# LightGCN scores on one core: loads reordered, column sums by two pairs, work moved between ACT, DVE and POOL

## The chip, the cores and the metric

The kernel runs on one core of one Trainium2 chip. The metric is device time in microseconds (us). The engines are TensorE (PE, with its weight loads as PEld), VectorE (DVE), ScalarE (ACT), GpSimd (POOL) and SyncE (SP, which here only issues transfers).

## What is computed

`R` is 2048 users by 750 items, the embedding has 64 columns, and everything is f32:

```
d_u = (1 + R.sum(axis=1)) ** -0.5 ;  d_i = (1 + R.sum(axis=0)) ** -0.5
fu = d_u[:, None] * user_emb ;  fi = d_i[:, None] * (item_feature_matrix @ feat_w + feat_b)
user_out = (d_u[:, None] * (fu + R @ fi)) @ gcn_w + gcn_b
item_out = (d_i[:, None] * (fi + R.T @ fu)) @ gcn_w + gcn_b
y = user_out @ item_out.T          # 2048 x 750
```

The multiplications by `gcn_w` are made early, on the embeddings and on the feature weights.

## The kernel before

The users form 16 tiles of 128, handled as 8 pairs. Each tile of ratings is 128x750 in SBUF (375 KB). A second, transposed copy `RT` comes in 8 transfers of 768 KB. There are two stages.

**First stage, while the ratings arrive.** SP issues all loads on one queue: tiles 0 and 1, the two halves of `WET` (weights and transposed embeddings), `S` (identity, feature weights, biases), tiles 2 and 3, the features `FT`, tiles 4 to 15, then `spread` and `RT`. For each tile ACT makes a pass over the ratings (L175) whose accumulator is the row sum. For each pair POOL makes degrees from two row sums (L231), then `du`, the inverse root, with a power (L233), then `duEW`, the embedding rows scaled by it (L239). PE multiplies embeddings by weights (`embed`, L362); DVE copies the two results out of PSUM into `EW` (L291). PE adds, for each tile, `duEW` transposed times the ratings into one bank (`aggregate`, L382, 8 instructions a pair). The column sums need a sum over the users: DVE adds the two tiles of a pair (`pair_sum`, L285) and PE adds the result over partitions with a matrix of ones (`column_sums`, L391, 8 instructions). Pairs 0 to 6 go through DVE; tiles 14 and 15 are summed by PE straight from the ratings. The feature weights (L368, L371), copied out by DVE as `FW` (L294), are multiplied with `FT` (L408); DVE makes `XT` of that (L299), which PE transposes (L415).

**The turn.** After the last column sums DVE transposes them (L315) and makes degrees (L318); POOL makes `di` of them with a power (L267). DVE scales the last pair's embeddings (L321). Now PE spreads `di` over the items (`item_scales`, L424) and DVE makes `Z` (L326), which `propagate` needs. DVE also makes `V1`, `V2`, `V3` (L332 to L337) of the aggregate, then `Vs` in two halves (L342), and ACT makes `Vo` (L199).

**Second stage.** `propagate` (L452) multiplies `RT` with `Z` for a group of pairs, on top of the users' own term `Q`, which `users_own` (L436) transposes into the bank. `Q` is the bias times `sdeg` plus `duEW`: for tiles 0 to 3 DVE makes it in four instructions (L312), for the others POOL (`biased`, L251 and L255) after `di`. `score` (L469) multiplies the result with `Vo` and then with `Vs`; ACT (L192) and DVE (L349) move the scores out of PSUM, and SP stores them.

Every engine runs its own list in the order written. PE's list, which the change rewrites, is:

```
            for j in range(2, 6):
                column_sums_of_pair(j)
                aggregate(j)
            column_sums_of_tile(TILES - 2)
            column_sums_of_pair(6)
            column_sums_of_tile(TILES - 1)
            aggregate(6)
            for j in range(2):
                users_own(j)
            aggregate(PAIRS - 1)
            item_scales()
```

Of the kernel before, what the change touches and what calls it, by code (L numbers as in the profile page):

```python
# [6 lines left out]
def lightgcn_scores(  # L7
# [8 lines left out]
):  # L16

# [9 lines left out]
    P = 128  # L27
    USERS, ITEMS = ratings.shape
    H = 64
# [23 lines left out]
    with ExitStack() as ctx:  # L53
# [15 lines left out]
        zeros = sb("zeros", [P, 1], mybir.dt.bfloat16)  # L69
# [36 lines left out]
        s_sdeg, s_bS, s_Q, s_QP = (sem(f"s_{n}") for n in ("sdeg", "bS", "Q", "QP"))  # L106
# [17 lines left out]
        def _(sp):  # L124
# [45 lines left out]
        def _(act):  # L170
            for t in range(TILES):
# [23 lines left out]
            act.wait_ge(s_du, PAIRS)  # L195
# [28 lines left out]
        def _(pool):  # L224
# [3 lines left out]
            def inverse_roots(j):  # L228
                both = slice(2 * j, 2 * j + 2)
                pool.wait_ge(s_rsum, 2 * j + 2)  # L230
                nc.gpsimd.tensor_scalar(rdeg[:, both], rsum[:, both], 1.0, FLOOR, ALU.add, ALU.max).then_inc(s_rdeg, 1)  # L231
                pool.wait_ge(s_rdeg, j + 1)
                nc.gpsimd.tensor_tensor(du[:, both], rdeg[:, both], half_neg[:, 0:2], ALU.pow).then_inc(s_du, 1)  # L233
# [8 lines left out]
            def degrees_scaled(n):  # L242

                tiles = slice(8 * n, 8 * n + 8)
                pool.wait_ge(s_du, 4 * n + 4)
                nc.gpsimd.tensor_tensor(sdeg[:, tiles], rdeg[:, tiles], du[:, tiles], ALU.mult).then_inc(s_sdeg, 1)

            def biased(n, first, k):
# [7 lines left out]
                                        ALU.add).then_inc(s_QP, 1)  # L256
# [12 lines left out]
            pool.wait_ge(s_small, 16)  # L269
            pool.wait_ge(s_sdeg, 1)  # L270
            pool.wait_ge(s_duEW, PAIRS - 1)
            biased(0, 4, 4)
            pool.wait_ge(s_sdeg, 2)
            pool.wait_ge(s_duEW_last, 1)
            biased(1, 8, 8)

        @block.vector
        def _(dve):
# [8 lines left out]

            pair_sum(0)
            for k in range(2):
                dve.wait_ge(s_EW_mm, k + 1)  # L290
                nc.vector.tensor_copy(EW[:, 4 * k:4 * k + 4, :, :],  # L291
                                      PB[B_U[k]][:, :].rearrange("p (j s h) -> p j s h", s=2, h=H)).then_inc(s_EW, 1)
# [11 lines left out]
            for j in range(2, LATE // 2):  # L304
                pair_sum(j)

            dve.wait_ge(s_small, 16)
            dve.wait_ge(s_sdeg, 1)
            dve.wait_ge(s_duEW, 2)

            for t in range(4):
                nc.vector.scalar_tensor_tensor(out=Q[:, t, :], in0=gb_row, scalar=sdeg[:, t:t + 1],  # L312
                                               in1=duEW[:, t, :], op0=ALU.mult, op1=ALU.add).then_inc(s_Q, 1)
# [5 lines left out]
            last = slice(TILES - 2, TILES)  # L319
            dve.wait_ge(s_du, PAIRS)  # L320
# [233 lines left out]
```

## Time and profile before

| | |
|---|---|
| median of 3 runs | 58.28 us (57.74 to 58.33) |
| the profiled execution | 58.13 us, its span 56.0 us |
| mean granted TensorE clock | 0.987 |
| PE busy | 49.7 us (89%) |
| DVE, ACT, POOL busy | 28.5, 28.0, 15.8 us |
| data moved | 19.84 MB, mean 354 GB/s |

The span runs from the first to the last instruction of the core; some 2.1 us of the profiled execution lie outside it. A busy share is a mean over both stages. Times in the rows count from the start of the span.

### The profile page before, as it was taken

How to read it: one execution, taken by the hardware profiler on the slowest of the kernel's cores; microseconds unless marked ns; L12 is line 12 of the kernel's file. 1: busy time of each engine (PE TensorE's matmuls, PEld its weight loads, DVE VectorE, ACT ScalarE, POOL GpSimd, SP SyncE). 2: the span in 40 equal slices, each digit the busy share in tenths (PEclk: the TensorE clock that was granted, in tenths of full speed). 3: DMA queues.
4: the chain of work that ended last, by engine and by line, in shares of the span. 5: the costliest groups of instructions: out<-in, count | busy, mean ns of one | idle time of the engine just before them, and what ended most of it. 6: DMA issues, size and time to landing. Idle time of an engine off the chain costs nothing.

```text
span 56.0 us, 1079 instructions
## 1 busy us (share of the span) xinstructions
PE 49.7 (89%) x403; PEld 27.4 (49%) x403; DVE 28.5 (51%) x42; ACT 28.0 (50%) x57; POOL 15.8 (28%) x35
## 2 busy tenths in 40 slices
PE   3998699999999999999999999999999999996000
PEld 1331698743342334434798465646645774961000
DVE  0005613895999999242299440295009708419100
ACT  4429009389999996540007530494039618439100
POOL 2000602444687668079996000000000000000000
PEclk9999999999999999999999999999999999999995
DMA  0799999999999999999999999987990599598991
GB/s 0 171 404 325 372 384 409 409 409 407 396 394 409 396 414 397 434 421 426 421 426 421 420 414 417 422 352 321 411 394 17 230 403 407 210 403 304 376 372 49
DMA packets 6052, 19.84 MB, mean 354 GB/s; under 512 B 800, under 2 KB 1696, under 8 KB 6048
## 3 DMA queue, kind: packets, MB, share of 16 engines
q1 hardware_dynamic: 5904, 19.59, 88.9%
q10 hardware_dynamic: 144, 0.19, 0.9%
q8 instruction: 3, 0.05, 0.3%
q14 instruction: 1, 0.01, 0.0%
HBM read 13.64 MB, written 6.14 MB: 353 GB/s over the span
## 4 chain that ended last, share of the span: by engine, by line
PE 79%; DMA 8%; DVE 3%; SPq 1%; issue 1%
PE PB L382 20%; PE PB L452 20%; PE PB L469 18%; DMA WET<-weights_emb_T 8%; PE PB L391 7%; PE PB L362 7%; DVE Y L349 3%; PE PB L436 3%; SPq L128 1%; PE PB L424 1%; PE PB L408 1%; PE PB L368 1%; PE PB L415 1%; PE PB L371 0%
## 5 line engine op out<-in xcount | busy, mean ns | idle before, releaser
L175 ACT ACTIVATE Y<-R 128x750 f32<-128x750 f32 x16 | 13.3, 829 | 7.3 <-DMA R<-ratings 6.8
L349 DVE TENSOR_SCALAR Y<-PB,du 128x375 f32<-128x375 f32 x16 | 9.7, 609 | 11.5 <-PE PB L469 11.3
L285 DVE TENSOR_REDUCE Y<-R 128x750 f32<-128x1500 f32 x7 | 11.6, 1708 | 3.9 <-DMA R<-ratings 3.9
L382 PE MATMUL PB<-R,duEW 128*64 128x375 f32 x64 | 11.9, 490 | 0.0
L452 PE MATMUL PB<-RT,Z 128*64 128x128 f32 (+1 forms) x144 | 11.5, 311 | 0.0
L192 ACT ACTIVATE Y<-PB,du 128x375 f32<-128x375 f32 x16 | 9.2, 573 | 3.2 <-PE PB L469 2.5
L452 PEld LDWEIGHTS PB<-RT,Z 128*64 128x64 f32 x144 | 8.5, 137 | 2.0 <-issue 0.3
L186 ACT COPY U<-PB 128x128 f32<-128x128 f32 (+1 forms) x6 | 1.8, 301 | 12.7 <-PE PB L452 12.7
L469 PE MATMUL PB<-Vo,U 64*128 64x375 f32 x32 | 6.8, 501 | 0.0
L469 PE MATMUL PB<-Vs,U 64*128 64x375 f32 x32 | 6.5, 482 | 0.0
L382 PEld LDWEIGHTS PB<-R,duEW 128*64 128x64 f32 x64 | 3.9, 135 | 5.1 <-issue 5.1
L233 POOL TENSOR_TENSOR du<-rdeg,half_neg 128x2 f32<-128x2 f32 x8 | 5.7, 709 | 0.7
L355 PE MATMUL PB<-zeros 128*128 128x512 bf16 x10 | 4.4, 631 | 0.9 <-DVE zeros L279 0.9
L231 POOL TENSOR_SCALAR rdeg<-rsum 128x2 f32<-128x2 f32 x8 | 1.7, 217 | 10.5 <-ACT Y L175 10.5
L362 PE MATMUL PB<-WET 128*128 128x128 f32 x16 | 3.8, 429 | 0.8 <-DMA WET<-weights_emb_T 0.8
L362 PEld LDWEIGHTS PB<-WET 128*128 128x128 f32 x16 | 3.5, 330 | 1.6 <-DMA WET<-weights_emb_T 1.6
L469 PEld LDWEIGHTS PB<-Vs,U 64*128 64x128 f32 x32 | 3.0, 187 | 1.9 <-issue 0.2
L469 PEld LDWEIGHTS PB<-Vo,U 64*128 64x128 f32 x32 | 2.8, 185 | 2.1 <-issue 1.1
L391 PE MATMUL PB<-Y,ones 128*32 128x192 f32 x56 | 3.8, 338 | 0.0
L239 POOL TENSOR_TENSOR duEW<-EW,du 128x128 f32<-128x128 f32 x7 | 2.9, 409 | 2.7 <-DVE EW L291 2.2
L175 ACT ACTIVATION_READ_ACCUMULATOR Y<-R 128x1 f32 x16 | 3.0, 186 | 0.0
L355 PEld LDWEIGHTS PB<-zeros 128*128 128x128 bf16 x10 | 1.3, 142 | 3.1 <-issue 2.2
(41 smaller groups left out, 26.4 us busy)
## 6 DMA issues: line engine op xcount, KB each, us to landing
RT<-ratings_T SPq DMA_DIRECT2D x8, 768.0 KB, 17.0
R<-ratings SPq DMA_DIRECT2D x16, 375.0 KB, 8.3
scores<-Y SPq DMA_DIRECT2D x6, 750.0 KB, 4.4
scores<-Y SPq DMA_DIRECT2D x5, 187.5 KB, 3.4
FT<-item_feat_T SPq DMA_DIRECT2D x1, 375.0 KB, 6.4
scores<-Y SPq DMA_DIRECT2D x1, 375.0 KB, 2.4
WET<-weights_emb_T SPq DMA_DIRECT2D x1, 320.0 KB, 4.4
WET<-weights_emb_T SPq DMA_DIRECT2D x1, 256.0 KB, 4.6
```

Source lines behind the costliest of these rows:

```text
L175: nc.scalar.activation(Y[:, t % 8 * ITEMS:(t % 8 + 1) * ITEMS], R[:, t, :], ACT.Identity, accum_out=rsum[:, t:t + 1]).then_inc(s_rsum, 1)
L192: nc.scalar.activation(scores_out(j, x, 0), PB[SLOTS[n % 3][0]][:, 0:HALF], ACT.Copy, scale=du[:, 2 * j:2 * j + 1]).then_inc(s_Y[0], 1)
L233: nc.gpsimd.tensor_tensor(du[:, both], rdeg[:, both], half_neg[:, 0:2], ALU.pow).then_inc(s_du, 1)
L239: nc.gpsimd.tensor_tensor(duEW[:, both, :], EW[:, j, :, :], du[:, both].unsqueeze(2) .to_broadcast([P, 2, H]), ALU.mult).then_inc(s_duEW, 1)
L285: nc.vector.reduce_sum(part(j), R[:, 2 * j:2 * j + 2, :].rearrange("p t i -> p i t"), AX.X).then_inc(s_part, 1)
L349: nc.vector.tensor_scalar(scores_out(j, x, 1), PB[SLOTS[n % 3][1]][:, 0:HALF], du[:, 2 * j + 1:2 * j + 2], None, ALU.mult).then_inc(s_Y[1], 1)
L355: nc.tensor.matmul(PB[B_XT][:, 0:columns], zeros[:, :].to_broadcast([P, P]), zeros[:, :].to_broadcast([P, columns]), start=True, stop=True)
L362: last = nc.tensor.matmul(PB[B_U[k]][:, P * n:P * n + P], ET[:, 4 * k + n, :], WD, start=True, stop=True, skip_group_check=True)
L382: last = nc.tensor.matmul(PB[B_G][H * b:H * b + H, 0:HALF], duEW[:, t, :], R[:, t, b * HALF:(b + 1) * HALF], start=(t == 0), stop=(t == TI ...
L391: last = nc.tensor.matmul(PB[B_CS][ONE * a:ONE * a + ONE, 0:CH * ONE], ones[:, :], chunks[:, :, STEP * a:STEP * a + ONE], start=first, sto ...
L452: last = nc.tensor.matmul(bank[H * s:H * s + H, at:at + k * P], Z[:, c, :], RT[:, first:first + k, c, s, :], start=False, stop=(c == CH - ...
L469: nc.tensor.matmul(PB[SLOTS[n % 3][s]][:, 0:HALF], U[rows, j, :], (Vs if x else Vo)[rows, :], start=True, stop=True).then_inc(s_S[s], 1)
```

## The change

The loads come in a new order: the first half of `WET` before tile 1, the second behind it, `S` behind tile 3, `FT` behind tile 5. ACT instead of DVE copies the embeddings out of PSUM (`embedded`), after the row sums of tiles 1 and 3. DVE adds the sums of two pairs into one (`added`) three times, so that PE makes three column sums for pairs 0 to 5 instead of six. `Q` of tiles 0 to 3 is made by POOL (`biased(0, 0, 4)`) after the third pair, and DVE's four instructions go. The last two tiles get `du`, `duEW` and their aggregate each by itself. The dummy products at the start were ten of 512 columns in bf16 and become two of 512 and one of 256 columns in f32. The feature bias is multiplied in one product instead of two. PE's list has a new order.

```diff
-        zeros = sb("zeros", [P, 1], mybir.dt.bfloat16)
+        zeros = sb("zeros", [P, 1])
...
             load(0)
+            sp.dma_start(WET[:, 0:half], weights_emb_T[:, 0:half]).then_inc(s_ET[0], 16)
             load(1)
-            sp.dma_start(WET[:, 0:half], weights_emb_T[:, 0:half]).then_inc(s_ET[0], 16)
             sp.dma_start(WET[:, half:], weights_emb_T[:, half:]).then_inc(s_ET[1], 16)
-            sp.dma_start(S[:, :], small).then_inc(s_small, 16)
             load(2)
             load(3)
+            sp.dma_start(S[:, :], small).then_inc(s_small, 16)
+            load(4)
+            load(5)
             sp.dma_start(FT[:, :], item_feat_T).then_inc(s_feat, 16)
-            for t in range(4, TILES):
+            for t in range(6, TILES):
                 load(t)
...
+            def embedded(k):
+                act.wait_ge(s_EW_mm, k + 1)
+                nc.scalar.copy(EW[:, 4 * k:4 * k + 4, :, :],
+                               PB[B_U[k]][:, :].rearrange("p (j s h) -> p j s h", s=2, h=H)).then_inc(s_EW, 1)
+
+            row_sums(0)
+            row_sums(1)
+            embedded(0)
+            row_sums(2)
+            row_sums(3)
+            embedded(1)
+            for t in range(4, TILES):
+                row_sums(t)
...
-            for j in range(4):
-                inverse_roots(j)
+            for j in range(3):
+                inverse_roots(j, 2 * j, 2)
                 scaled(j)
-            degrees_scaled(0)
-            for j in range(4, PAIRS - 1):
-                inverse_roots(j)
+            degrees_scaled(0, 4, 2)
...
+            biased(0, 0, 4)
+            for j in range(3, PAIRS - 1):
+                inverse_roots(j, 2 * j, 2)
                 scaled(j)
-            inverse_roots(PAIRS - 1)
+            inverse_roots(PAIRS - 1, TILES - 2, 1)
+            inverse_roots(PAIRS, TILES - 1, 1)
             pool.wait_ge(s_cdeg, 1)
             nc.gpsimd.tensor_tensor(di[:, :], cdeg[:, :], half_neg[:, 0:CH], ALU.pow).then_inc(s_di, 1)
-            degrees_scaled(1)
+            degrees_scaled(4, 12, PAIRS + 1)
...
-            biased(0, 4, 4)
+            biased(1, 4, 4)
...
+            biased(2, 8, 8)
...
+            def added(n):
+                dve.wait_ge(s_part, 2 * n + 2)
+                nc.vector.tensor_tensor(part(2 * n), part(2 * n), part(2 * n + 1), ALU.add).then_inc(s_quad, 1)
+
             pair_sum(0)
-            (the copies of EW, L291)
+            pair_sum(1)
             (the copy of FW, L294)
-            pair_sum(1)
+            added(0)
+            pair_sum(2)
             (XT, L299)
-            for j in range(2, LATE // 2):
-                pair_sum(j)
-            (Q of tiles 0 to 3, L312)
+            pair_sum(3)
+            added(1)
+            pair_sum(4)
+            pair_sum(5)
+            added(2)
+            pair_sum(6)
+            scaled_last(0)
             (csum, L315; cdeg, L318)
-            (duEW of the last pair, L321)
+            scaled_last(1)
...
-            for _ in range(10):
-                warm(4 * P)
+            warm(4 * P)
+            warm(4 * P)
+            warm(2 * P)
             embed(0)
             embed(1)
+            aggregate(0)
             feature_weights()
+            aggregate(1)
+            features()
+            aggregate(2)
             pe.wait_ge(s_ones, 1)
-            column_sums_of_pair(0)
-            aggregate(0)
-            features()
-            column_sums_of_pair(1)
-            aggregate(1)
+            column_sums_of_two_pairs(0)
             features_by_item()
-            for j in range(2, 6):
-                column_sums_of_pair(j)
-                aggregate(j)
+            for j in range(2):
+                users_own(j)
+            aggregate(3)
+            aggregate(4)
+            column_sums_of_two_pairs(1)
+            aggregate(5)
+            column_sums_of_two_pairs(2)
             column_sums_of_tile(TILES - 2)
             column_sums_of_pair(6)
             column_sums_of_tile(TILES - 1)
             aggregate(6)
-            for j in range(2):
-                users_own(j)
-            aggregate(PAIRS - 1)
+            aggregate_tile(TILES - 2)
+            aggregate_tile(TILES - 1)
             item_scales()
```

The lines in parentheses name statements that are in the listing above. `scaled_last(n)` waits for `du` of its tile and scales that tile's 64 columns.

## Rows read from the trace of the kernel before

**Rows 1.** The chain that ended last, in order of time: start us, us, what

```profile
...
6.12 3.75 PE PB L362 x16
9.87 0.53 PE PB L368 x2
...
23.06 1.14 PE PB L391 x24
24.20 1.41 PE PB L382 x8
...
25.97 1.41 PE PB L382 x8
27.39 0.64 PE PB L424 x12
...
30.65 1.46 PE PB L469 x8
...
```

**Rows 2.** DVE in order of time: start us, busy us, line, what, count

```profile
...
13.17 0.62 DVE L299 TENSOR_SCALAR XT<-PB,FW 128x384 f32<-128x384 f32 x1 [0.67 <-PE PB L408]
13.70 8.20 DVE L285 TENSOR_REDUCE Y<-R 128x750 f32<-128x1500 f32 x5
...
28.66 0.55 DVE L335 TENSOR_TENSOR V<-PB,V 128x375 f32<-128x375 f32 x1
...
29.82 1.08 DVE L342 TENSOR_SCALAR Vs<-V,S 64x375 f32<-64x375 f32 x2
...
```

**Rows 3.** ACT in order of time, the row sums of three tiles

```profile
...
9.43 0.83 ACT L175 ACTIVATE Y<-R 128x750 f32<-128x750 f32 x1
...
20.93 0.83 ACT L175 ACTIVATE Y<-R 128x750 f32<-128x750 f32 x1
...
23.04 0.83 ACT L175 ACTIVATE Y<-R 128x750 f32<-128x750 f32 x1 [1.19 <-DMA R<-ratings]
...
```

**Rows 4.** POOL in order of time, from the eighth row sum on

```profile
...
15.24 0.22 POOL L231 TENSOR_SCALAR rdeg<-rsum 128x2 f32<-128x2 f32 x1 [0.44 <-ACT Y L175]
...
20.16 0.40 POOL L239 TENSOR_TENSOR duEW<-EW,du 128x128 f32<-128x128 f32 x1
...
24.05 0.22 POOL L231 TENSOR_SCALAR rdeg<-rsum 128x2 f32<-128x2 f32 x1 [1.50 <-ACT Y L175]
24.35 0.71 POOL L233 TENSOR_TENSOR du<-rdeg,half_neg 128x2 f32<-128x2 f32 x1
25.03 1.32 POOL L267 TENSOR_TENSOR di<-cdeg,half_neg 128x6 f32<-128x6 f32 x1
...
27.17 0.73 POOL L255 TENSOR_TENSOR Q<-bS,duEW 128x256 f32<-128x256 f32 x1
...
28.98 1.28 POOL L255 TENSOR_TENSOR Q<-bS,duEW 128x512 f32<-128x512 f32 x1
```

**Rows 5.** PE in order of time, the dummy products at the start

```profile
...
0.91 4.45 PE L355 MATMUL PB<-zeros 128*128 128x512 bf16 x10 [0.91 <-DVE zeros L279]
...
```

**Rows 6.** Groups by line and form, PSUM copies: busy us, mean ns

```profile
...
L291 DVE COPY EW<-PB 128x512 f32<-128x512 f32 x2 | 1.4, 692 | 2.7 <-PE PB L362 2.7
...
L186 ACT COPY U<-PB 128x256 f32<-128x256 f32 x2 | 0.7, 372 | 5.1 <-PE PB L452 5.1
...
```

**Rows 7.** DVE and POOL beside each other: duration ns min/median/max

```profile
...
L312 DVE SCALAR_TENSOR_TENSOR Q<-S,sdeg,duEW x4: 272/278/421, 21.8 to 22.5; 128x64 f32<-128x64 f32 x4
...
L239 POOL TENSOR_TENSOR duEW<-EW,du x7: 399/399/467, 9.0 to 22.1; 128x128 f32<-128x128 f32 x7
...
L342 DVE TENSOR_SCALAR Vs<-V,S x2: 413/526/640, 29.8 to 30.5; 64x375 f32<-64x375 f32 x2
...
```

**Rows 8.** The page's granted TensorE clock in 40 slices, in tenths

```profile
...
PEclk9999999999999999999999999999999999999995
...
```

**Rows 9.** Weight loads of 128x128 f32: count, duration ns min/median/max, starts

```profile
...
L362 PEld LDWEIGHTS PB<-WET x16: 287/333/333, 6.1 to 9.2; 128*128 128x128 f32 x16
...
L436 PEld LDWEIGHTS PB<-S,Q x8: 137/139/143, 25.5 to 47.5; 128*128 128x128 f32 x8
...
```

More of the change, by code:

```diff
@@ L105, in lightgcn_scores @@
         s_rsum, s_rdeg, s_du, s_duEW = (sem(f"s_{n}") for n in ("rsum", "rdeg", "du", "duEW"))
-        s_sdeg, s_bS, s_Q, s_QP = (sem(f"s_{n}") for n in ("sdeg", "bS", "Q", "QP"))
+        s_sdeg, s_bS, s_Q = (sem(f"s_{n}") for n in ("sdeg", "bS", "Q"))
+        s_quad = sem("s_quad")
         s_part, s_cs_mm, s_csum, s_cdeg = (sem(f"s_{n}") for n in ("part", "cs_mm", "csum", "cdeg"))
@@ L170, in _, with row_sums @@
         def _(act):
-            for t in range(TILES):
+            def row_sums(t):
                 act.wait_ge(s_R[t], 16)
@@ L226, in _, with inverse_roots @@
             pool.wait_ge(s_half, 1)
[L228 to L233, printed above, removed]
+            def inverse_roots(n, first, k):
+                tiles = slice(first, first + k)
+                pool.wait_ge(s_rsum, first + k)
+                nc.gpsimd.tensor_scalar(rdeg[:, tiles], rsum[:, tiles], 1.0, FLOOR,
+                                        ALU.add, ALU.max).then_inc(s_rdeg, 1)
+                pool.wait_ge(s_rdeg, n + 1)
+                nc.gpsimd.tensor_tensor(du[:, tiles], rdeg[:, tiles], half_neg[:, 0:k], ALU.pow).then_inc(s_du, 1)
             def scaled(j):
@@ L240, in scaled, with degrees_scaled @@
                                         .to_broadcast([P, 2, H]), ALU.mult).then_inc(s_duEW, 1)
-            def degrees_scaled(n):
-                tiles = slice(8 * n, 8 * n + 8)
-                pool.wait_ge(s_du, 4 * n + 4)
+            def degrees_scaled(first, k, parts):
+                tiles = slice(first, first + k)
+                pool.wait_ge(s_du, parts)
                 nc.gpsimd.tensor_tensor(sdeg[:, tiles], rdeg[:, tiles], du[:, tiles], ALU.mult).then_inc(s_sdeg, 1)
@@ L302, in _, with scaled_last @@
                                     FW[:, H:H + 1], None, ALU.add).then_inc(s_X, 1)
-            for j in range(2, LATE // 2):
-                pair_sum(j)
[L307 to L313, printed above, removed]
+            pair_sum(3)
[4 more added lines that the diff above has]
+            pair_sum(6)
+            def scaled_last(n):
+                t = TILES - 2 + n
+                dve.wait_ge(s_du, PAIRS + n)
+                dve.wait_ge(s_EW, 2)
+                nc.vector.tensor_scalar(duEW[:, t, :], EW[:, PAIRS - 1, n, :], du[:, t:t + 1], None,
+                                        ALU.mult).then_inc(s_duEW_last, 1)
+            scaled_last(0)
             dve.wait_ge(s_cs_mm, 1)
@@ L318, in _ @@
             nc.vector.tensor_scalar(cdeg[:, :], csum[:, :, 0], 1.0, FLOOR, ALU.add, ALU.max).then_inc(s_cdeg, 1)
-            last = slice(TILES - 2, TILES)
-            dve.wait_ge(s_du, PAIRS)
-            nc.vector.tensor_tensor(duEW[:, last, :], EW[:, PAIRS - 1, :, :], du[:, last].unsqueeze(2)
-                                    .to_broadcast([P, 2, H]), ALU.mult).then_inc(s_duEW_last, 1)
+            scaled_last(1)
             dve.wait_ge(s_di, 1)
@@ L394, in column_sums, with column_sums_of_two_pairs @@
                     last.then_inc(s_cs_mm, 1)
+            def column_sums_of_two_pairs(n):
+                pe.wait_ge(s_quad, n + 1)
+                column_sums(part(2 * n), first=(n == 0))
             def column_sums_of_pair(j):
                 pe.wait_ge(s_part, j + 1)
-                column_sums(part(j), first=(j == 0))
+                column_sums(part(j))
             def column_sums_of_tile(t):
```

54 lines of the change are left out of this document (23 added, 31 removed).

## Prediction

> **What bounds the kernel now.** I read the chain of waits first. From 6.12 us on it is TensorE without a break: the embedding products start when their weights have landed, and each piece begins where the one before ended, up to the item scales at 27.39 and the scores behind them [rows 1]. What lies behind 27.39 the change leaves as it is, so the gain is the time by which the item scales start earlier, as long as the second stage can follow. Next I read the other engines in order of time, to see who comes next when PE gets lighter. There are three.
>
> - DVE adds five pairs in 8.20 us without idling, 1.64 each [rows 2].
> - The last tile: ACT had waited 1.19 us for its landing and begins its sum at 23.04; behind it POOL goes through degree, power and `di`, done at 25.03 + 1.32 = 26.35 [rows 3, 4]. PE comes to the item scales 1.04 us later. More than about 1 us is not to be had here unless this chain moves too.
> - POOL hands over `duEW` of the sixth pair at 20.16 + 0.40 = 20.56 [rows 4].
>
> **The change, part by part.**
>
> *PE.* Three of nine column sums go. Three cost 1.14 in a row [rows 1], so 0.38 each and 1.14 off. The transposes of `Q` for pairs 0 and 1, which fill 24.20 + 1.41 = 25.61 to 25.97, move ahead of the fourth aggregate, where PE will wait for `duEW` anyway: 0.36 off the tail. The second bias product I count as nothing. From the sixth aggregate on the new list is aggregate (1.41), four column sums (1.52), two aggregates (2.82). Started at 20.56 it ends at 26.31.
>
> *Start.* The dummy products take 4.45 us in bf16 [rows 5]. In f32 a product of 128 columns is two instructions, 16 in 3.75 us [rows 1], so 0.47 for 128 columns and 4.7 for the new 1280. They end near 5.5 instead of 5.36. The first half of `WET` now passes tile 1 and lands before that; the embedding runs from about 5.5 to 9.3 instead of 9.87. Tile 1 waits behind it by about a microsecond, and ACT with it, which nobody feels as PE is in the embedding. `S` now has the same bytes ahead of it as tile 3 had, so it lands near 9.4 [rows 3]. PE then does the first aggregate (1.41), and the feature weights (0.53 and a little [rows 1]): DVE is past `FW` at about 11.4.
>
> *DVE.* It loses two copies of 0.69 [rows 6] and the four instructions of `Q`, and gains three additions of 750 columns. The trace has none. From below: 750 columns at the pace of the pair sums, 1.64 for 1500, is 0.82; from above: twice the 0.55 of an addition of 375, 1.10 [rows 2]. I take 0.9, nearer to the lower end as a fixed part is paid once. From 11.4 on DVE has 3 x 0.9 + 5 x 1.64 + 0.53 (`XT`, 13.70 - 13.17) = 11.43 us of work and ends pair 6 at 22.8, where before it ended at 21.90. Its slack is therefore spent: PE needs that sum, and behind it come two column sums and 2.82 of aggregates, so 22.8 + 0.76 + 2.82 = 26.4. The two small scalings of the last tiles wait for single powers; behind them on DVE is only the transposition of the column sums, and `di` has until 24.9 for that.
>
> *ACT.* Two copies of 512 columns: between 0.37 (256 columns) and DVE's 0.69 [rows 6], I take 0.6. The first stands ahead of tile 2's sum and waits for the first embedding, near 7.4; the second is ready when asked for. They lie where ACT waits for loads. If this cover fails, ACT still has 1.19 us at the end [rows 3] before tile 15 is touched; only beyond that would they cost their 1.2.
>
> *POOL.* Degrees, bias and `Q` of four tiles: from `di` (26.35) to the end of the same work of four tiles (27.17 + 0.73 = 27.90) it took 1.55 [rows 4]. It goes ahead of pair 3. Pair 2 is some 0.9 earlier, since its loads now pass `FT`, and POOL idles 0.44 of each pair [rows 4]; what is left of 1.55, some 0.2, is made up by pair 4. At the end the pair of powers becomes two single ones. A power of 2 columns takes 0.71 and one of 6 takes 1.32, 0.15 a column, so 0.56 (bounds 0.4 and 0.71). Tile 14's runs before tile 15 is summed. `di` then ends at 24.05 + 0.30 + 0.56 + 1.32 = 26.2.
>
> *Sum.* Three ends close together: 26.2 (`di`), 26.3 (PE behind POOL), 26.4 (PE behind DVE). They meet each other, too. DVE's `Q` instructions beside a POOL operation took up to 421 ns for 272, and POOL's multiplication up to 467 for 399; the first `Vs` beside POOL's `Q` took 640 for 413 [rows 7]. Two operands in SBUF are what the additions have. I take 0.1 each for the three, 0.3, between nothing and the case below: 26.7, a gain of 27.39 - 26.7 = 0.7.
>
> The second stage can follow that far and little further. PE wants `Vs` one score half behind 30.65, at 31.38; it was done at 29.82 + 1.08 = 30.90 [rows 1, 2]. But `Vs` waited for POOL's long `Q` (28.98 to 30.26), by 0.23, so until about 30.05 [rows 4, 7], and that moves only by 0.15, with `di`. New: 29.9 + 0.41 + 0.44 = 30.75, against 31.38 - 0.7 = 30.68. So 0.7 is about what gets through. Against the profiled execution: 58.13 - 0.7 = **57.4 us**. The profiled execution lies 0.15 below the median, inside the three runs, and I make no more of it.
>
> What the additions beside POOL cost decides the sign. The Trainium skill ("SBUF — State Buffer", section "SBUF: two separate sides") says that DVE instructions with two SBUF inputs and POOL's operations share a port pair under an exclusive lock, so that whoever comes second waits for the whole instruction. The rows agree that there is a wait, of 0.07 to 0.23 us; for an operation as long as these additions no row shows it.
>
> **Rivals.**
>
> *A, the additions and POOL shut each other out (slower).* Each addition waits for a whole power, 0.71, or POOL for a whole addition, which then delays the next one. For it: the lengthened rows above; POOL is busy for over half of this stretch. Against it: the lengthening seen is small. Price: 3 x 0.71 = 2.1 on DVE, pair 6 at 24.9, item scales at 24.9 + 3.58 = 28.5, 1.1 later than now: 59.2. It decides from a delay of 1.0 on (27.39 - 3.58 = 23.8 against 22.8); half of it gives no change. By the skill's rule taken at its word this is the case. Chance 0.12.
>
> *B, the low clock lasts longer (no change).* The granted clock reads full in nearly all slices [rows 8]. Yet a weight load of 128 columns takes 333 ns in the embedding and 139 later [rows 9]: up to about 10 us the durations are those of 1.2 GHz, then of 2.4, after dummy products, a short gap and the embedding. The new list has gaps between the first aggregates. If two of them ran at 1.2 GHz, 2.8 us more less the waits of 1.3 between them, DVE would be past `FW` 1.5 later: 22.8 + 1.5 + 3.58 = 27.9, 58.6. Half of it: 57.9. With smaller meetings on DVE and a later last tile I give everything that ends within 1% 0.27.
>
> *C, the meetings cost nothing.* Then `di` decides, 26.2, and `Vs` slips in ahead of POOL: 1.2 less, 56.9. Chance 0.11, included in faster below.
>
> *D, the change does nothing:* that needs the last tile to land a microsecond later, after the same bytes in another order; included in the 0.27.
>
> **How the numbers follow.** My own case, a gain between 0.45 and 1.0, has 0.5; with C it makes 0.61 for below 57.7, which is 1% under the median of 58.28 (1% is about what a measurement can tell from none). Within 1%: 0.27. Slower by over 1%, above 58.9: A, 0.12. The range of 8 in 10 goes from C, 56.8, to a gain of nothing with the spread of the runs, 58.3.
>
> **What would show it.** Right: the item scales starting near 26.7, ahead of 27.39; pair 6's sum ending by 23.2; additions of 0.9; `Vs` just ahead of its score. Wrong: additions of 1.5 or more, or powers of 1.5, that show A; weight loads of 290 to 333 ns behind the embedding, that show B; a last row sum later than 23.04.

## The result, and the profile after

The changed kernel is slower: median 59.19 us against 58.12 of the kernel before, 20 runs each, ratio 1.0117 [1.0079, 1.0154]. The ratios here leave disturbed executions out, which the medians contain. The profiled execution took 58.91 us, its span is 56.7 us; before it was 58.13 and 56.0. I had forecast 57.4.

The chain of waits of the changed kernel, in order of time (start us, us, what); L405 is the aggregate, L419 the column sums, L456 the item scales, L498 the scores:

```profile
16.88 1.01 POOL duEW L259
...
18.28 0.72 POOL du L253
...
19.07 0.41 POOL duEW L259
...
19.52 1.48 PE PB L405 x8
21.00 0.47 PE PB L419 x8
21.47 1.41 PE PB L405 x8
22.89 1.53 PE PB L419 x32
24.41 2.67 PE PB L405 x16
27.09 0.66 PE PB L456 x12
...
29.53 1.20 DVE Vs L370
...
30.76 0.42 DVE Vs L370
...
31.23 0.90 PE PB L498 x4
32.13 0.37 PE PB L465 x2
```

The item scales start at 27.09, 0.30 ahead of [rows 1], not 0.7. Then the chain leaves TensorE for `Vs`, whose first half takes 1.20; the scores end at 32.13, where before the pieces of [rows 1] ended at 30.65 + 1.46 = 32.11. From here on both kernels run alike, up to DVE's last evictions (start, busy, line, what), first of the kernel before, then of the changed one:

```profile
50.20 1.87 DVE L349 TENSOR_SCALAR Y<-PB,du 128x375 f32<-128x375 f32 x3 [1.94 <-PE PB L469]
```

```profile
50.22 1.87 DVE L377 TENSOR_SCALAR Y<-PB,du 128x375 f32<-128x375 f32 x3 [1.94 <-PE PB L498]
```

The last ends at 52.09 (before 52.07). So nothing was gained or lost by then. The loss is behind it, where SP waits for the last stores to land. SP's waits (line, what it waited for: us in total, times, longest), in the same order:

```profile
SPq L53 <- DMA scores<-Y: 2.9, 1, 2.9
```

```profile
SPq L54 <- DMA scores<-Y: 3.6, 1, 3.6
```

In the trace's landing events the last store arrives 3.56 us behind the last eviction before (55.63) and 4.26 after (56.35). The sum: 0.30 gained up to the item scales, 0.32 lost from there to the last eviction, 0.70 lost behind it, 0.06 outside the span: 0.78, from 58.13 to 58.91.

What lies among these stores shows in the DMA table. The section on queues counts packets, MB and share of 16 engines; here 47.9 to 49.5 us of the changed kernel:

```profile
q1 hardware_dynamic: 78, 0.41, 63.2%
q8 instruction: 1, 0.02, 4.0%
```

and 43.0 to 44.8 us of the kernel before:

```profile
q1 hardware_dynamic: 50, 0.30, 42.1%
q8 instruction: 1, 0.02, 3.3%
```

Each run has three such transfers of instructions on queue 8, 16 KB that keep one of the 16 DMA engines for about 1 us (4.0% of 16 engines in 1.6 us is 1.0). They start at 20.88, 31.20 and 43.59 before and at 23.34, 33.80 and 48.16 after. TensorE's list has 806 rows (products and weight loads) before and 746 after; the third transfer starts when 658 of them have started before, and 688 after. The third fell where hardly any stores were under way; with 60 rows fewer it comes 4.6 us later, while the last stores are issued. SP in order of time (start, us, line, what, count), the two stores issued from 48.2 us on, before and after:

```profile
48.21 1.35 SPq L154 DMA_DIRECT2D scores<-Y  x2
```

```profile
48.23 2.13 SPq L158 DMA_DIRECT2D scores<-Y  x2
```

SP takes 0.78 longer over the same two issues, beside the transfer. The last store is issued only 0.07 later all the same (52.34 for 52.27), so SP's longer issue is a mark of the transfer and not the path to the end. The path runs over one DMA engine. Windows of the end (the last two numbers are the DMA share and GB/s), before and after:

```profile
55.00:55.50 0.50, 0.00 (x0) 0.00 (x0) 0.00 (x0) 0.00 (x0) 0.00 (x0) 0.50 0.00 0
```

```profile
55.00:55.50 0.50, 0.00 (x0) 0.00 (x0) 0.00 (x0) 0.00 (x0) 0.00 (x0) 0.88 0.06 21
```

One engine of 16 is a share of 0.06. In the trace's packets all 16 are done by 54.93 before; in the changed kernel fewer than four are left from 54.91 on, and the last goes on to 55.66, 0.73 later. That it is the engine which carried the transfer the trace doesn't name.

### The profile page after: what moved, and what is told of

Same layout as the page of the kernel before. It is cut to its first block, busy times and chain, and to the rows that moved or that the text cites. A ratio compares the mean times of both kernels' runs of the same rounds, so it can differ in the third digit from the quotient of the medians.

```text
span 56.7 us, 1025 instructions
## 1 busy us (share of the span) xinstructions
PE 46.2 (82%) x373; PEld 25.8 (45%) x373; DVE 29.8 (52%) x40; ACT 29.0 (51%) x59; POOL 19.5 (34%) x39
## 2 busy tenths in 40 slices
DMA packets 6052, 19.84 MB, mean 350 GB/s; under 512 B 800, under 2 KB 1696, under 8 KB 6048
## 4 chain that ended last, share of the span: by engine, by line
PE 48%; DVE 9%; POOL 8%; issue 2%; POOLq 0%
PE PB L498 16%; PE PB L481 15%; PE PB L405 10%; PE PB L419 4%; DVE Y L377 3%; DVE Vs L370 3%; POOL du L253 3%; POOL duEW L259 3%; PE PB L465 2%; POOL Q L275 1%; PE PB L456 1%; POOL bS L271 1%; DVE V L363 1%; DVE V L365 1%; DVE V L360 1%
## 5 line engine op out<-in xcount | busy, mean ns | idle before, releaser
L405 PE MATMUL PB<-R,duEW 128*64 128x375 f32 x64 | 11.6, 487 | 2.8 <-POOL duEW L259 2.7
L405 PEld LDWEIGHTS PB<-R,duEW 128*64 128x64 f32 x64 | 4.1, 135 | 8.0 <-POOL duEW L259 4.6
L498 PE MATMUL PB<-Vo,U 64*128 64x375 f32 x32 | 6.8, 501 | 0.0
L498 PE MATMUL PB<-Vs,U 64*128 64x375 f32 x32 | 6.6, 488 | 0.0
L253 POOL TENSOR_TENSOR du<-rdeg,half_neg 128x2 f32<-128x2 f32 (+1 forms) x9 | 6.1, 675 | 0.8
L250 POOL TENSOR_SCALAR rdeg<-rsum 128x2 f32<-128x2 f32 (+1 forms) x9 | 2.6, 289 | 8.8 <-ACT Y L179 8.3
L383 PE MATMUL PB<-zeros 128*128 128x512 f32 (+1 forms) x6 | 4.0, 830 | 0.9 <-DVE zeros L302 0.9
L259 POOL TENSOR_TENSOR duEW<-EW,du 128x128 f32<-128x128 f32 x7 | 3.9, 561 | 0.5
L498 PEld LDWEIGHTS PB<-Vs,U 64*128 64x128 f32 x32 | 2.9, 186 | 2.3 <-DVE Vs L370 0.6
L498 PEld LDWEIGHTS PB<-Vo,U 64*128 64x128 f32 x32 | 2.7, 185 | 2.1 <-issue 1.1
L390 PE MATMUL PB<-WET 128*128 128x128 f32 x16 | 2.3, 284 | 1.4 <-DMA WET<-weights_emb_T 1.4
L383 PEld LDWEIGHTS PB<-zeros 128*128 128x128 f32 x6 | 1.7, 304 | 2.8 <-issue 1.9
L314 DVE TENSOR_TENSOR Y<-Y 128x750 f32<-128x750 f32 x3 | 2.8, 936 | 0.1
L275 POOL TENSOR_TENSOR Q<-bS,duEW 128x256 f32<-128x256 f32 (+1 forms) x3 | 2.7, 908 | 0.2
```

The costliest lines, as they stand in the source:

```text
L253: nc.gpsimd.tensor_tensor(du[:, tiles], rdeg[:, tiles], half_neg[:, 0:k], ALU.pow).then_inc(s_du, 1)
L259: nc.gpsimd.tensor_tensor(duEW[:, both, :], EW[:, j, :, :], du[:, both].unsqueeze(2) .to_broadcast([P, 2, H]), ALU.mult).then_inc(s_duEW, 1)
L275: nc.gpsimd.tensor_tensor(Q[:, tiles, :], bS[:, tiles, :], duEW[:, tiles, :], ALU.add).then_inc(s_Q, 1)
L314: nc.vector.tensor_tensor(part(2 * n), part(2 * n), part(2 * n + 1), ALU.add).then_inc(s_quad, 1)
L383: nc.tensor.matmul(PB[B_XT][:, 0:columns], zeros[:, :].to_broadcast([P, P]), zeros[:, :].to_broadcast([P, columns]), start=True, stop=True)
L405: last = nc.tensor.matmul(PB[B_G][H * b:H * b + H, 0:HALF], duEW[:, t, :], R[:, t, b * HALF:(b + 1) * HALF], start=(t == 0), stop=(t == TI ...
```

## The experiments

The rivals: **the instruction transfer** delays the last stores; **`Vs`** waits for POOL's long `Q` and so eats what the first stage gained; **the additions** stall POOL or DVE in the first stage; **the low clock** returns in gaps of TensorE. Ratios are against the kernel before on the same chip (its median there 57.7 to 58.2). "Tail" is the time from the end of the last eviction to the last landing in the profiled execution.

**e1_pad: the transfer moved, with 64 more rows on TensorE.** In two gaps of its list 16 one-column f32 products are put.

```diff
+            def pad(count):
+                for _ in range(count):
+                    nc.tensor.matmul(PB[6][0:ONE, 0:1], zeros[:, :].to_broadcast([P, ONE]),
+                                     zeros[:, :], start=True, stop=True)
             feature_weights()
+            pad(8)
             aggregate(1)
...
                 users_own(j)
+            pad(8)
             aggregate(3)
```

> The changed kernel with sixteen one-column dummy products more on TensorE, 64 instructions, put into two gaps where it waits for POOL; they change no result. In the changed kernel the last eviction ends where it did before (52.1 us), and the last store lands 0.7 later; the third 16 KB instruction transfer starts at 48.16 instead of 43.59. Theory 1 (that transfer holds up one DMA engine just ahead of the last stores): the transfer moves back to 43 to 44, into the stretch without stores, the last store lands within 3.6 us of the last eviction's end, and the time falls by 0.5 to 0.8 to 58.1 to 58.4, even with the kernel before. Rival (the later landing has another cause, in the stores or in chance): 58.8 to 59.2 as the changed kernel. Rival 2 (POOL and DVE in the first stage are the whole loss): no change either.

Measured: 1.0055 [1.0005, 1.0105], median 58.55. The tail is 3.56, as before the change, and SP's issue of the two stores takes 1.36 again. By the ratios half of the loss is gone with nothing but useless work added, though the two intervals overlap. The profiled execution itself was a long one (60.33), and it shows the fourth rival. Its windows of 1 us (span and length, busy share of PE, PEld, DVE, ACT, POOL, then the granted clock, DMA share, GB/s):

```profile
13.00:14.00 1.00, 1.00 (x6) 0.45 (x8) 1.00 (x1) 0.00 (x0) 0.83 (x2) 0.72 1.06 411
14.00:15.00 1.00, 1.00 (x6) 0.39 (x4) 0.32 (x1) 0.96 (x3) 0.79 (x4) 0.50 1.01 399
15.00:16.00 1.00, 1.00 (x6) 0.47 (x4) 0.00 (x0) 0.99 (x3) 0.92 (x2) 0.50 1.02 393
```

The clock falls to 0.50, the 1.2 GHz level, after TensorE had idled for 0.96 us between the embeddings and for 0.33 and 0.82 ahead of the first two aggregates:

```profile
13.00 2.37 PE L405 MATMUL PB<-R,duEW 128*64 128x375 f32 x8 [0.82 <-POOL duEW L259]
```

This aggregate takes 2.37 for 1.41, and the item scales come 2 us later. Of 20 executions of the changed kernel five took 60.5 to 60.9 us at a mean granted clock of 0.956 to 0.968, the others at most 59.4 at 0.975 and more. Of the 23 of the kernel before on this chip none took over 58.4; on the chip of e12_q_dve one took 59.14 at 0.954. e11_changed, the changed kernel profiled once more, shows the same fall, to 0.50 from 13 to 15 us. Idling alone doesn't bring it: the changed kernel's first profile idles for 1.41, 0.15 and 1.42 at the same places, and its granted clock reads 1.00 up to 20 us.

**e2_hold: POOL waits with the long `Q` until `Vs` is made.**

```diff
             pool.wait_ge(s_duEW_last, 2)
+            pool.wait_ge(s_Vs, 2)
             biased(2, 8, 8)
```

> The changed kernel, with POOL's last bias and Q (tiles 8 to 15) held back until both halves of Vs are written. Theory 2 (the first Vs took 1.20 us beside POOL's Q, 0.41 by itself, and TensorE waited for it): both Vs take 0.41 to 0.45 each, the first product with Vs starts at about 30.8 instead of 31.23, the last eviction ends 0.4 to 0.5 earlier, and the time falls by 0.4 to about 58.5; it stays above the kernel before, as the third instruction transfer still falls among the last stores. Rival (TensorE is held by its own products there): Vs shorter, last eviction within 0.1 of 52.1, time unchanged.

Measured: 1.0134 [1.0091, 1.0177], median 58.54: no gain in time. The mechanism is right all the same. DVE in order of time, both halves of `Vs`:

```profile
29.75 0.85 DVE L371 TENSOR_SCALAR Vs<-V,S 64x375 f32<-64x375 f32 x2
```

They take 0.85 together for 1.62, and its chain passes from propagate to the scores without a break:

```profile
27.31 0.64 PE PB L457 x12
27.95 2.62 PE PB L482 x48
30.57 1.46 PE PB L499 x8
32.03 0.37 PE PB L466 x2
```

From the item scales to the last eviction it takes 24.69 instead of 25.00. But its item scales came at 27.31 in that execution, 0.22 later than in the changed kernel, the last eviction at 52.00, and the tail, 4.34, was still the long one.

**e3_pad_hold: both.**

> Both edits: the sixteen dummy products, and POOL's last Q held back until Vs is written. Theories 1 and 2 together: last eviction at 51.6 to 51.7, last store within 3.6 us of it, time 57.6 to 57.9, 0.3 to 0.5 under the kernel before; that is what the first stage gained (item scales at 27.09 instead of 27.39) and a little more. If only one of the two is a cause, 58.1 to 58.5; if neither, 58.9.

Measured: 1.0060 [1.0024, 1.0095], median 58.11. Last eviction at 51.58, tail 3.68. Against e2_hold on the same chip the pad gives 0.43 us, with intervals that just overlap. Not all of it need be the tail: between the two profiles the tail is 0.66 shorter, but the item scales also start 0.45 earlier, at 26.86, and the pad's part in that isn't known. This profile took 57.77 and its last eviction comes 0.49 ahead of that of the kernel before; the timed executions are still 0.6% behind, and no trace shows where.

**e4_pairs: no additions; TensorE makes six column sums of pairs again.**

```diff
-            added(0)
...
-            column_sums_of_two_pairs(0)
+            column_sums_of_pair(0)
+            column_sums_of_pair(1)
```

> The changed kernel without the three additions: six column sums of pairs again, in the places of the three. Theory 3 (each addition makes POOL wait, 0.5 to 0.6 us beside it): POOL's scalings take 0.40 and its degrees 0.22 all along, di ends 0.6 to 0.8 earlier than 26.49, DVE ends pair 6 by 22.2 instead of 23.49; TensorE has 24 products of 192 columns in place of 12, some 1.1 us more, so the item scales start at 27.1 to 27.4, and the time is that of the changed kernel within 0.4, less if the instruction transfers, moved by 24 products, fall better. Rival (the waits come from the order of POOL's list, not from the additions): scalings of 0.9 to 1.0 remain, di at 26.5, item scales at 27.5 or later.

Measured: 1.0111 [1.0059, 1.0163], median 58.22. It shows what the additions do, and to whom. POOL's scalings by groups, 8 to 24 us (busy us, mean ns, idle before), first here and then in the changed kernel (9 to 24 us, without the first pair):

```profile
L259 POOL TENSOR_TENSOR duEW<-EW,du 128x128 f32<-128x128 f32 x7 | 2.8, 399 | 0.5
```

```profile
L259 POOL TENSOR_TENSOR duEW<-EW,du 128x128 f32<-128x128 f32 x6 | 3.5, 588 | 0.5
```

The two engines of the changed kernel in order of time (start, busy, line, what), DVE and then POOL:

```profile
11.03 0.93 DVE L314 TENSOR_TENSOR Y<-Y 128x750 f32<-128x750 f32 x1
...
16.70 0.94 DVE L314 TENSOR_TENSOR Y<-Y 128x750 f32<-128x750 f32 x1
...
20.92 0.94 DVE L314 TENSOR_TENSOR Y<-Y 128x750 f32<-128x750 f32 x1
21.78 1.71 DVE L308 TENSOR_REDUCE Y<-R 128x750 f32<-128x1500 f32 x1
```

```profile
14.99 0.72 POOL L275 TENSOR_TENSOR Q<-bS,duEW 128x256 f32<-128x256 f32 x1
...
16.88 1.01 POOL L259 TENSOR_TENSOR duEW<-EW,du 128x128 f32<-128x128 f32 x1
...
20.64 0.40 POOL L259 TENSOR_TENSOR duEW<-EW,du 128x128 f32<-128x128 f32 x1
21.21 0.73 POOL L250 TENSOR_SCALAR rdeg<-rsum 128x2 f32<-128x2 f32 x1 [0.17 <-ACT Y L179]
...
25.16 1.33 POOL L292 TENSOR_TENSOR di<-cdeg,half_neg 128x6 f32<-128x6 f32 x1
...
29.24 1.27 POOL L275 TENSOR_TENSOR Q<-bS,duEW 128x512 f32<-128x512 f32 x1
```

Each POOL operation that starts inside an addition ends 0.08 to 0.25 us behind it: 17.89 after 17.64, 21.94 after 21.86, and 12.21 after 11.96. They grow by 0.52, 0.61 and 0.51 us; the additions do not grow here. In other runs they do where they start inside a scaling of POOL, up to 1.11 (at 19.84 in e12_q_dve). A power that starts inside an addition doubles, here in e9_list, beside an addition from 16.14 to 17.08:

```profile
16.21 1.43 POOL L251 TENSOR_TENSOR du<-rdeg,half_neg 128x2 f32<-128x2 f32 x1
```

In e4_pairs, without the additions, the fifth pair's scaling ends at 18.81 (19.47 in the changed kernel) and the fifth aggregate starts at 18.86 for 19.52:

```profile
18.41 0.41 POOL duEW L259
...
18.86 1.48 PE PB L397 x8
```

Yet two column sums more stand behind it, and the item scales start at 27.03. The tail is 3.40, its third transfer at 43.70. The profiled execution took 58.03, but the kernel before takes 57.74 in the median on this chip, and that 1.1% I can't assign.

**e5_four: on top of e3_pad_hold, one DVE reduction over four tiles instead of two sums and an addition.**

```diff
-            pair_sum(0)
-            pair_sum(1)
-            added(0)
+                nc.vector.reduce_sum(part(2 * n), R[:, 4 * n:4 * n + 4, :].rearrange("p t i -> p i t"),
+                                     AX.X).then_inc(s_quad, 1)
```

> On top of e3 (dummy products of one column, POOL's last Q held back): DVE adds four tiles in one reduction, three times, in place of two pair sums and an addition; the rest of DVE's list is as before. One source in SBUF instead of two, 3000 columns at the pace of the pair sums, 3.2 to 3.3 us, against 4.2. Theory 3 (the additions hold up POOL and, through POOL and the longer DVE list, the last pair sum and the aggregates): POOL's scalings take 0.40 throughout, pair 6 is summed by 23.2 (23.49 in the changed kernel), the item scales start at 26.4 to 26.7, and the time is 0.3 to 0.5 below that of e3, so 0.3 to 0.6% under the kernel before, where e3 was 0.6% over it. Rival (the first stage is bound by the landing of the tiles or by POOL's list even without the waits): the item scales at 27.0 or later, time as e3.

Measured: 1.1200 [1.1128, 1.1271]. DVE's groups in it:

```profile
L315 DVE TENSOR_REDUCE Y<-R 128x750 f32<-128x3000 f32 x3 | 16.0, 5358 | 0.0
```

5.36 us for 3000 elements, 1.8 ns each, where a pair's 1500 take 1.71, 1.1 ns each. DVE became the bound; on the additions this says nothing.

**e6_fill: e2_hold with TensorE's gaps filled by 8 products of 256 columns and 8 of one.**

> On top of the changed kernel with POOL's last Q held back: eight dummy products of 256 columns and eight of one column in three gaps of TensorE (between the two embeddings, behind the feature weights, ahead of the fourth aggregate), 64 instructions as in e3; they change no result. In the profiled execution of e1 the granted clock fell to 0.50 from 13 to 17 us, after three idle stretches of 0.3 to 1.0 us, two products' times doubled and everything behind was 2.2 us later. Theory 4 (idle stretches in the first stage let the clock fall in some executions): no execution over 59.3, the median near the fastest, 57.6 to 58.0. Rival (the clock falls for a cause outside the list): executions of 59.4 and more as often as in e1 and e3, 3 or 4 of 12.

Measured: 1.0161 [1.0110, 1.0212], median 58.47. The slowest of its 6 executions took 58.98 and the granted clock was 1.0 throughout the profiled one. But e2_hold, the same without the filling, had none over 58.74 in 6 either, so that the low clock comes from the gaps is not shown. And the filling costs: the item scales start at 27.70, for 27.31 in e2_hold. **e7_four_fill**, the same filling on e5_four:

> e5 and e6 together: one reduction over four tiles, the gaps of TensorE filled, POOL's last Q held back, the third instruction transfer at 43 to 44. All theories together: item scales at 26.4 to 26.7, last eviction at 51.2 to 51.5, the last store within 3.6 us of it, time 0.5 to 1.0% under the kernel before, and no execution over 59.3. If the first stage is bound elsewhere: as e6.

Measured: 1.1290 [1.1189, 1.1391]; four-tile reductions bound it too.

**e8_loads: e3_pad_hold with the loads in the order of before.**

> e3 with the loads in the order of the kernel before (tile 1 ahead of both halves of WET, then S, tiles 2 and 3, FT). Theory: the order is worth little, since TensorE waits later for POOL and DVE anyway: the embedding starts near 6.1 instead of 5.3, tile 1 is summed at 5.6 instead of 6.9, the item scales start within 0.3 of e3's, time within 0.3 of e3. Rival (the order makes or breaks the start): over 0.5 either way.

Measured: 1.0135 [1.0074, 1.0195], median 58.94; the low clock was in its profile from 14 to 18 us. By itself the load order decides nothing that these runs can tell.

**e9_list: the lists mended.** Loads in the old order; `FW` on DVE ahead of pair 1 and `XT` ahead of pair 2; the feature weights ahead of the first aggregate; POOL's `Q` behind pair 1; the hold of e2_hold; three products of 256 columns and 13 of one in the gaps.

```diff
             embed(1)
-            aggregate(0)
             feature_weights()
-            aggregate(1)
+            aggregate(0)
             features()
-            aggregate(2)
+            fill(2)
+            aggregate(1)
+            features_by_item()
...
+            fill(1)
+            pad(13)
+            aggregate(2)
```

> The changed kernel with its parts kept (additions, copies by ACT, Q of the first tiles on POOL, single scalings of the last tiles) and its lists mended: loads in the order before, feature weights ahead of the first aggregate, FW copied by DVE ahead of pair 1, XT made ahead of pair 2, POOL's Q of tiles 0 to 3 behind pair 1 instead of pair 2, POOL's last Q held back until Vs is written; three dummy products of 256 columns and thirteen of one column fill TensorE's gaps and put the third instruction transfer back to about 43.6. Theory (DVE, which ended pair 6 at 23.49, and POOL's backlog held TensorE's last aggregates; the transfer and Vs took the rest): pair 6 ends by 22.9, item scales at 26.4 to 26.8, last eviction at 51.2 to 51.6, last store within 3.7 us, 0.5 to 1.2% under the kernel before. Rival (additions and POOL's Q cost by themselves what they save, wherever they stand): item scales at 27.1 or later, even with the kernel before or 0.6% over it as e3.

**e10_list_nopad: e9_list without the 13 one-column products. e11_changed: the changed kernel beside both.**

> As e9 without the thirteen one-column products (52 instructions less). Theory 1: the third instruction transfer moves to 47 to 48, the last store lands 4.1 to 4.4 us behind the last eviction instead of 3.4 to 3.7, and the time is 0.5 to 0.8 over e9; the last eviction stays within 0.2 of e9's. Rival: no difference to e9 within 0.2.

> The changed kernel itself, beside e9 and e10 on the same chip: 1.0 to 1.3% over the kernel before, third instruction transfer at about 48, last store 4.2 us or more behind the last eviction, the first Vs 1.0 to 1.3 us. If it is not, the landing of the stores varies by itself and theory 1 has to go.

Measured on one chip: e9_list 1.0011 [0.9960, 1.0062], median 58.22; e10_list_nopad 1.0063 [1.0010, 1.0115], 58.63; e11_changed 1.0152 [1.0076, 1.0229], 59.14. The mended list brings the whole loss back and no more. Without the 13 products SP's issue is the same 1.38 and the tail 0.18 longer; the third transfer, at 45.81, lies among the stores, and at the end a few DMA engines go on for 0.58 us after the rest, for 0.17 in e9_list. That this is the 0.4 us of the medians isn't shown: e10's profile is the shorter of the two, and the intervals overlap. What holds e9_list now is the last loads. ACT in order of time, its wait for tile 14:

```profile
22.41 0.83 ACT L177 ACTIVATE Y<-R 128x750 f32<-128x750 f32 x1 [1.38 <-DMA R<-ratings]
```

Its first transfer started at 19.92, among the loads. Of the 16 parts in which a tile lands, 15 of tile 14 were there at 21.02 and the last at 22.39. The kernel before has the same: its first transfer starts at 20.88, 15 parts of tile 15 land by 21.86 and the last at 23.02, and that is ACT's wait of 1.19 in [rows 3]. A last part 1.1 to 1.6 us behind the fifteenth is in the five profiles with the first transfer by 20.88 and in e3_pad_hold (21.28); in the eleven others (21.00 to 23.46) it is 0.7 at most. In the changed kernel, with the first at 23.34, all of tile 15 was there at 22.10, and ACT summed it at 22.12 without a wait.

**e12_q_dve: e9_list with `Q` of tiles 0 to 3 on DVE again, behind pair 6. e14_q_dve_nopad: the same without the 13 products.**

```diff
-            biased(0, 0, 4)
...
+            for t in range(4):
+                nc.vector.scalar_tensor_tensor(out=Q[:, t, :], in0=gb_row, scalar=sdeg[:, t:t + 1],
+                                               in1=duEW[:, t, :], op0=ALU.mult, op1=ALU.add).then_inc(s_QD, 1)
             scaled_last(0)
```

> e9 with Q of tiles 0 to 3 made by DVE again, in four instructions behind pair 6, and transposed by TensorE behind the last aggregate; POOL's 1.5 us go. If POOL's Q is what keeps the scalings late: the sixth pair's duEW is there by 20.7 instead of 21.56, the item scales start at 26.4 to 26.7, the time is 0.3 to 0.6 below e9, 0.4 to 1% under the kernel before. If the additions do it: duEW of the sixth pair stays at 21.2 or later, the item scales at 27.0 or later, the time as e9.

> e12 without its thirteen one-column products. If the transfers decide: the first at 21.5 to 23, no tile but perhaps the last late, pair 6 summed by 22.6, item scales at 26.2 to 26.6, last eviction at 50.9 to 51.4; the third at 45 to 47, last store 3.9 to 4.3 behind the last eviction; time 0.2 to 0.7 below the kernel before. If the first stage is bound by something else: item scales at 27.0 or later, time 0.3 to 0.6 over the kernel before.

Measured: 1.0074 [1.0036, 1.0112] and 1.0090 [1.0043, 1.0138]. POOL was free early, the sixth pair scaled at 20.16 instead of 21.56 in e9_list, and still nothing was gained: tile 13 kept ACT waiting for 1.61 us (first transfer at 18.93), the seventh scaling ended at 23.62, and the item scales started at 27.22. e12_q_dve is also the run that doesn't fit: third transfer at 43.70, SP's issue 1.36, and a tail of 4.14; one of the 16 parts of its last store landed 0.5 us behind the other 15. Its page and that of e14_q_dve_nopad have what the other pages lack, a second 8 KB transfer of instructions, on queue 14:

```profile
q14 instruction: 2, 0.02, 0.1%
```

It starts at 54.52 here and at 54.42 in e14_q_dve_nopad, among the last stores. In e14_q_dve_nopad the third transfer is at 48.19 besides, the issue 2.10 and the tail 4.16, and two parts of the last store are 0.5 late. So the late part of e12_q_dve may well be that transfer's, but no run takes it away. The pad doesn't show in these two times.

**e13_list_pairs: e9_list without the additions and the pad.**

> e9 without the three additions (six column sums of pairs in place of three), and without the thirteen one-column products, so that the instructions are about as many; POOL's Q stays behind pair 1. If the additions keep POOL late: powers of 0.71 and scalings of 0.40 throughout, the sixth pair's duEW by 20.7, but 1.1 us more of column sums on TensorE: item scales at 26.8 to 27.3, time within 0.3 of e9. If POOL's Q does it: duEW at 21.2 or later, item scales at 27.6 or later, time 0.5 over e9.

Measured: 1.0028 [0.9979, 1.0077], median 58.31, tail 3.52. POOL's scalings took 0.40 and its powers 0.70 throughout and the seventh pair was scaled at 22.19 (23.13 in e9_list): without the additions POOL is free, with them TensorE is lighter, and the time is the same.

**e15_dummies: the kernel before with the new dummy products only.**

```diff
-            for _ in range(10):
-                warm(4 * P)
+            warm(4 * P)
+            warm(4 * P)
+            warm(2 * P)
```

> The kernel before with one part of the change: two f32 dummy products of 512 columns and one of 256 in place of ten of 512 in bf16 (8 instructions less). If TensorE's first 10 us are on its path: the embedding takes 2.0 instead of 3.75 where the clock is up by then, the aggregates follow POOL's scalings, and the item scales start 0.4 to 0.9 earlier, time 0.3 to 0.8 lower. If not: within 0.2 of the kernel before.

Measured: 1.0010 [0.9962, 1.0058]. They are worth nothing either way. No version beats the kernel before.

**The transfer in all runs.** Profiled executions, us:

| kernel | third transfer starts | ahead of the last eviction's end | SP's issue of the two stores | tail |
|---|---|---|---|---|
| before | 43.59 | 8.5 | 1.35 | 3.56 |
| changed | 48.16 | 3.9 | 2.13 | 4.26 |
| e11_changed | 49.53 | 4.0 | 1.95 | 3.95 |
| e2_hold | 48.02 | 4.0 | 2.33 | 4.34 |
| e14_q_dve_nopad | 48.19 | 3.8 | 2.10 | 4.16 |
| e10_list_nopad | 45.81 | 5.8 | 1.38 | 3.98 |
| e12_q_dve | 43.70 | 8.4 | 1.36 | 4.14 |
| e1_pad | 45.98 | 8.3 | 1.36 | 3.56 |
| e3_pad_hold | 43.28 | 8.3 | 1.36 | 3.68 |
| e4_pairs | 43.70 | 8.3 | 1.38 | 3.40 |
| e5_four | 52.98 | 8.3 | 1.37 | 3.64 |
| e6_fill | 44.15 | 8.2 | 1.36 | 3.74 |
| e7_four_fill | 50.34 | 8.4 | 1.38 | 3.37 |
| e8_loads | 45.09 | 8.3 | 1.36 | 3.46 |
| e9_list | 43.63 | 8.3 | 1.38 | 3.80 |
| e13_list_pairs | 44.19 | 8.3 | 1.37 | 3.52 |
| e15_dummies | 43.84 | 8.3 | 1.36 | 3.44 |

In the four executions with the transfer about 4 us ahead SP's issue takes 1.95 to 2.33, in the thirteen others 1.35 to 1.38 without exception. The mark is there in the others too, one store earlier. Where the transfer comes 8.2 to 8.5 us ahead it lies beside the issue of the fifth 750 KB store, near 44.5 in the kernel before, which takes 0.70 to 0.99 in all twelve and 0.33 in the five others. The longest of the six issues of this kind, before and after (min, median and max in ns):

```profile
L147 SPq DMA_DIRECT2D scores<-Y x6: 332/338/721, 32.9 to 47.7; - x6
```

```profile
L151 SPq DMA_DIRECT2D scores<-Y x6: 332/333/348, 32.9 to 47.7; - x6
```

The tails go along, 3.95 to 4.34 against 3.37 to 3.80, but for e10_list_nopad and e12_q_dve. In the packets these two look like the four: in all six a few DMA engines, at most three, go on for 0.58 to 0.95 us after the rest, in the eleven others for 0.04 to 0.30. In e10_list_nopad the third transfer lies among the stores, and e12_q_dve has the transfer on queue 14.

## Why the prediction was wrong

*The sum stopped at the turn.* It said that what lies behind 27.39 the change leaves as it is. That step failed. Of the gap between 57.4 and 58.91, 0.39 is the item scales (27.09 for 26.7), 0.32 the way from there to the last eviction, and 0.70 the tail: a shorter list of TensorE moved a transfer of instructions, and no term or rival of mine had that. Moving it back with useless products took SP's issue back to 1.36 each time. From e2_hold to e3_pad_hold it took 0.66 off the tail, and the time fell by 0.43; from e14_q_dve_nopad to e12_q_dve it took off nothing. The Trainium skill ("Runtime: NRT & Kernel Launch", section "Instruction fetch mechanics") says that crossing a 16 KiB block of instructions is mostly hidden. The profile shows no wait of TensorE for instructions, so for TensorE the traces agree. For the stores beside it the cost isn't hidden: SP's issue of two is 0.6 to 1.0 us longer.

*The meetings of additions and POOL, "0.1 each", were 0.52, 0.61 and 0.51.* This is the term of the first stage that failed. The additions themselves were right, 0.93 for 0.9. Each stall went on to one of the three ends of my sum. The first kept the second pair's scaling until 12.21, and behind it came the second aggregate, the feature products and `XT`, for which DVE waited 0.84; so pair 6 ended at 21.78 + 1.71 = 23.49 for 22.8. (In e4_pairs `XT` starts at 13.84 instead of 14.42.) The second put the fifth pair's scaling to 19.47, where the chain enters TensorE: without it 27.09 becomes 26.5, by that end alone. The third put the last powers off, so `di` ended at 25.16 + 1.33 = 26.49 for 26.2, though tile 15 was summed at 22.12, 0.9 earlier than in [rows 3]. I had taken that landing for one of the loads' own; by the timing in the seventeen profiles it was held up by the first transfer of instructions, which the new list moved out of the loads. Rival A named the lock, with either engine as the loser, but priced only DVE, at 2.1 us, and DVE hardly waited: each of its three additions began while a POOL operation was running (powers until 11.22 and 16.81, a scaling until 21.03), and took 0.93 or 0.94. The Trainium skill ("SBUF — State Buffer", section "SBUF: two separate sides") has whoever comes second wait for the whole instruction. POOL's three operations, which came second to an addition, agree; the additions that came second to a power don't: the third of e9_list began 0.41 us ahead of a power's end and took 0.94.

*POOL's `Q` in the first stage* was costed about right: in e4_pairs the fifth pair was scaled at 18.81 (before 18.64), so of the 0.2 left over 0.17 was still there; ahead of the sixth pair POOL waits for ACT again.

*`Vs`, forecast at 30.75, was done at 31.18.* The mechanism was right: `Vs` waits for POOL's long `Q`. The size was off. I had that `Q` 0.15 earlier than in [rows 4], with `di`, and it came 0.26 later, at 29.24 for 1.27 us; these 0.41 are nearly all of the 0.43. `Vs` itself was ready 0.29 earlier, at 29.53, and waited 0.79 on its first half for the 0.23 before. e2_hold shows the cause by taking it away.

*The start* was better than forecast: the first embedding ran from 4.87 to 6.00, eight instructions in 1.13 us where 16 had taken 3.75, and the second ended at 8.54 for 9.3. The granted clock reads 1.00 in this stretch of both kernels, so the profile doesn't say why. ACT's copies took 0.57 for 0.6, a single power 0.56 as forecast, and `FW` was past at 11.1 for 11.4.

*Rival B* is half right. The slow products at the start don't last longer, they are gone earlier; but the granted clock falls at 12 to 13 us in some executions, and costs 2 us there, more than I priced it at.

Open: what sets the place of the third transfer (e10_list_nopad and e14_q_dve_nopad both have 758 rows, and theirs start after 674 and 708), what brings the low clock, and the timed runs of e4_pairs. Not tried by themselves: ACT's copies, the single scalings of the last two tiles and the one bias product. Executions of one kernel differ by up to 0.8 us, and the pieces here are 0.3 to 0.7, so single profiles carry the mechanism and not the third digit.

## What to carry to other kernels

A sum that ends where the last changed instruction ends is not a time: look at what the change moves in the queues behind it, the transfers of instructions among them. A late landing in the trace of before can be such a transfer too, and move with the list. Where two engines meet on a lock, ask which of them comes second and what its slack is, rather than adding a little to both. Work taken off the engine that bounds a stage gave little here, where the loads' landing, POOL, DVE and that engine end within half a microsecond or so of each other.

## What the runs showed of the hardware

- Each run had three 16 KB transfers of instructions, with 172 to 294 rows of TensorE between two of them, each of 0.88 to 1.43 us on one DMA engine. Among the last loads one of a tile's 16 parts came 1.1 to 1.6 us behind the others, in six profiles. Beside the last stores SP took 1.95 to 2.33 over two issues that take 1.36 otherwise, and a few DMA engines went on for 0.60 to 0.95 us after the rest.
- A DVE reduction over four tiles costs 1.8 ns an element, one over two tiles 1.1.
- A DVE addition of two operands in SBUF (0.94 us) held up POOL operations that began inside it until 0.07 to 0.26 us behind its end, for a degree of 0.22 us as for a scaling of 0.40; a power of 0.71 took 1.42 to 1.47. The other way round an addition that began inside a power took 0.94, one that began inside a scaling up to 1.11.
- The granted clock can be full at 5 us and fall to 0.50 at 13, in e1_pad after TensorE had idled for 0.96, 0.33 and 0.82 us; the changed kernel shows it in some executions and not in others.
